# Four weighing pieces, one a step, and repeated products in the lead of the 16x8-head attention layers

### What is the reference?

```python
def _L0_xattn_ref(x, context, Wq, bq, Wk, bk, Wv, bv, Wo, bo):   # 8 x 256 queries, 8 x 512 keys
    q, k, v = heads(x @ Wq + bq), heads(context @ Wk + bk), heads(context @ Wv + bv)
    ...
    p = softmax(clamp(q @ k.T * 8 ** -0.5)); out = (p @ v) @ Wo + bo

def _L1_attn_ref(x, Wk, Wq, Wo, bo):          # 8 x 256 queries and keys
    attn = jax.nn.softmax(dot, axis=-1)
    out = jnp.einsum('bhqk,bhkd->bhqd', attn, v)

def _L3_xattn_ref(x, cross, ...):             # 8 x 256 queries, 8 x 512 keys
    scores = jnp.einsum('bhld,bhcd->bhlc', q, v) / math.sqrt(DH)
    qkv = jnp.einsum('bhlc,bhcd->bhld', jax.nn.softmax(scores, axis=-1), v)
    qkv = qkv.reshape(b, l, e)                # heads are not moved back first
```

### What was edited?

In the two layers of 512 keys (`spaced`), the weighing of a group of four heads is cut into four pieces, one key tile of all four heads in each step, issued between the step's two pairs of turned scores; the clamped layer goes from groups of two to groups of four, with 9 PT buffers where it had 5. The copies, turns and normalisations move LAG steps later. The rows' return in the last cross attention takes another step. In all three layers TensorE repeats f32 products of `first_h` into the PSUM bank of the weighing, which is free then: WARM of them after the first step's jobs, and some columns in each step of the lead part. ScalarE gets one Exp at the start of the layer.

```diff
-    WG = 2 if clamp else HG
-    NPS, NPT = 3, 5 if clamp else 8
+    spaced = NKT == 4
+    FIRST_PIECE = 6 if clamp else 5
+    PIECES = NKT if spaced else 1
+    LAG = FIRST_PIECE + PIECES - 6
+    NPS, NPT = 3, 9 if clamp else 8
+    WARM = 16 if from_ctx else 12
-    APART, BACK = (4, 6) if from_ctx else (9, 9)
+    APART, BACK = (4, 14) if from_ctx else (9, 9)
...
-                moves[H * b + 13 + 8 * i].append(("out", b, i))
-                moves[H * b + 18 + 8 * i].append(("back", b, i))
+                moves[H * b + 13 + LAG + 8 * i].append(("out", b, i))
+                moves[H * b + 16 + LAG + 8 * i].append(("back", b, i))
...
-            def weigh(first):
+            def weigh(g, piece):
...
-                pe.wait_ge(clamped if clamp else exp_ready, (first + WG) * (1 if clamp else NU))
-                for kt in range(NKT):
-                    for n in range(first, first + WG):
+                if clamp:
+                    pe.wait_ge(clamped, first + HG)
+                else:
+                    pe.wait_ge(exp_ready, NU * (first + HG - 1) + tiles[-1] // 2 + 1)
+                for kt in tiles:
+                    for n in range(first, first + HG):
...
+            def repeat(*widths):
+                rows_of = m.first_h[:].rearrange("p t d -> p (t d)")
+                for w in widths:
+                    nc.tensor.matmul(psO[:, 0, 0:w], m.first_h[:, 0], rows_of[:, 0:w], start=True, stop=True)
...
+                if n == FIRST:
+                    repeat(*([S] * WARM))
...
+                    if weighs and u == 0 and spaced:
+                        weigh(g, piece)
+                if n < 0:
+                    repeat(*((S, P) if from_ctx else (3 * P // 2,)))
+                if weighs and not spaced:
+                    weigh(g, piece)
...
+            nc.scalar.activation(warm[:], m.half[:, 0:1], ACT.Exp)
...
-                            act.wait_ge(pv_done, (n - NPT) // WG + 1)
+                            act.wait_ge(pv_done, PIECES * ((n - NPT) // HG) + (2 * u + 2 if spaced else 1))
```

More of the change, by code:

```diff
@@ L796, in layer_attention_heads8 @@
     NB, NV, NC = (3, 3, 3) if from_ctx else (4, 6, 0)
-    WG = 2 if clamp else HG
-    NPS, NPT = 3, 5 if clamp else 8
+    spaced = NKT == 4
[3 more added lines that the diff above has]
+    NPS, NPT = 3, 9 if clamp else 8
     NSU = H * SPB
     NH = B * H
+    WARM = 16 if from_ctx else 12
     LEAD, PREP, STAGE, EARLY, DVE_SPLITS = (HH + 6, 38, 7, 3, 1) if from_ctx else (HH + 10, 52, 9, 4, 3)
     LATE_V = H + 7
-    APART, BACK = (4, 6) if from_ctx else (9, 9)
+    APART, BACK = (4, 14) if from_ctx else (9, 9)
     DEPTH = 60.0
-    FIRST, LAST = -LEAD, NH + (16 if head_major else BACK + 2)
+    FIRST, LAST = -LEAD, NH + (21 if head_major else BACK + 2)
     NO = 2 if head_major else 1
@@ L821, in layer_attention_heads8 @@
         for i in range(NO):
-            jobs[H * b + 22 + 8 * i if head_major else H * (b + 1) + BACK].append(("A", b, i))
-            jobs[H * b + 23 + 8 * i if head_major else H * (b + 1) + BACK + 1].append(("O", b, i))
+            jobs[H * b + 24 + 8 * i if head_major else H * (b + 1) + BACK].append(("A", b, i))
+            jobs[H * b + 31 + 5 * i if head_major else H * (b + 1) + BACK + 1].append(("O", b, i))
         stage_at = min(at + 3 + (STAGE if at == H * b - PREP else EARLY), prep_step(b + 1) + 1) if b else FIRST
@@ L836, in layer_attention_heads8 @@
         jobs[n].sort(key=lambda job: (job[0] == "M", job[1] if n == FIRST else 0))
+        moves[n].sort(key=lambda move: move[0] == "back")
     place = {job: n for n, job in enumerate(job for n in range(FIRST, LAST) for job in jobs[n])}
@@ L860, in layer_attention_heads8 @@
         mx = sb("mx", [P, 2, TB, H])
+        warm = sb("warm", [P, 1])
         negm, mp = sb("negm", [HH, S]), sb("mp", [HH, PARTS, S], BF16)
@@ L1101, in values @@
                 await_job(dve, ("V", b, 0))
-                wait(dve, pv_done, H // WG * (b - NV + 1))
+                wait(dve, pv_done, PIECES * NG * (b - NV + 1))
                 src = psM[:, 0:NKT * D].rearrange("p (t h d) -> p t h d", t=NKT, d=DH)
@@ L1188, in _ @@
                     m.first_rows(dve)
-                if n >= 11 and (n - 11) % 8 == 0 and (n - 11) // 8 < NH // 8:
-                    normalise((n - 11) // 8)
+                at = n - LAG - 11
+                if at >= 0 and at % 8 == 0 and at // 8 < NH // 8:
+                    normalise(at // 8)
         @block.tensor
@@ L1273, in scores_turned @@
                 ins.then_inc(st_ready, 1)
-            def weigh(first):
[L1277 to L1281, removed]
-                pe.wait_ge(clamped if clamp else exp_ready, (first + WG) * (1 if clamp else NU))
-                for kt in range(NKT):
-                    for n in range(first, first + WG):
+            def weigh(g, piece):
+                b, first = g // NG, g * HG
+                if piece == 0:
+                    if g % NG == 0:
+                        await_read(pe, ("V", b, 0))
+                    wait(pe, ot_ready, g if spaced else g - 1)
+                tiles = [piece] if spaced else range(NKT)
+                if clamp:
[4 more added lines that the diff above has]
+                    for n in range(first, first + HG):
                         r = n % HG * HW
@@ L1300, in _ @@
                     run(job)
-                if n >= 7 and (n - 7) % HG == 0 and (n - 7) // HG < NH // HG:
-                    turn_group((n - 7) // HG)
+                if n == FIRST:
+                    repeat(*([S] * WARM))
+                at = n - LAG - 7
+                if at >= 0 and at % HG == 0 and at // HG < NH // HG:
+                    turn_group(at // HG)
+                at = n - FIRST_PIECE
+                g, piece = at // HG, at % HG
+                weighs = at >= 0 and g < NH // HG and piece < PIECES
                 ahead = n + LEAD
@@ L1308, in _ @@
                         scores_turned(n // H, n % H, u)
-                if n % WG == 1 and 0 <= n - WG - 1 < NH:
-                    weigh(n - WG - 1)
+                    if weighs and u == 0 and spaced:
[4 more added lines that the diff above has]
+                    weigh(g, piece)
         @block.scalar
         def _(act):
+            nc.scalar.activation(warm[:], m.half[:, 0:1], ACT.Exp)
             if bq is not None:
@@ L1346, in copy_group @@
             def copy_group(g):
-                act.wait_ge(pv_done, HG // WG * (g + 1))
+                act.wait_ge(pv_done, PIECES * (g + 1))
                 wait(act, group_turned, g - 1)
@@ L1361, in _ @@
                     read(job)
-                if n >= 6 and (n - 6) % HG == 0 and (n - 6) // HG < NH // HG:
-                    copy_group((n - 6) // HG)
+                at = n - LAG - 6 + spaced
+                copies = at >= 0 and at % HG == 0 and at // HG < NH // HG
+                if copies and not (spaced and n < NH):
+                    copy_group(at // HG)
                 if 0 <= n < NH:
                     for u in range(NU):
+                        if copies and spaced and u == 1:
+                            copy_group(at // HG)
                         i = n * NU + u
```

### What does the profiler show before the change?

The page is one execution under the profiler, slowest core; times in us unless marked ns, Lnnn a source line. Parts: engine busy times, 40 slices in busy tenths (PEclk is TensorE's granted clock), DMA queues, the critical chain, the costliest instruction groups (busy, mean ns, idle before and its releaser), DMA issues. The chain is left out here.

```text
span 2191.2 us, 36755 instructions
## 1 busy us (share of the span) xinstructions
PE 1915.1 (87%) x12191; PEld 1145.4 (52%) x12191; DVE 1467.6 (67%) x3509; ACT 1122.0 (51%) x2883; POOL 626.8 (29%) x837
## 2 busy tenths in 40 slices
PE   6879999989997788866999998887889888699996
PEld 3535454434443455545666666565666666344443
DVE  6468889745452655478766666675888787467773
ACT  4325555544331466443656664432666566267763
POOL 7453432211101542300010000733433332423312
PEclk9859999999998799988999999996999999689998
DMA  1043232089661431100000000101000000433421
GB/s 43 3 106 95 49 75 58 2 191 210 156 150 26 105 78 42 31 14 20 19 1 1 1 1 4 37 22 46 1 1 1 1 1 1 107 88 79 87 55 31
DMA packets 118056, 111.91 MB, mean 51 GB/s; under 512 B 56165, under 2 KB 93840, under 8 KB 115856
## 3 DMA queue, kind: packets, MB, share of 16 engines
q1 hardware_dynamic: 79984, 91.76, 17.4%
q0 software_dynamic: 4608, 16.78, 3.1%
q10 hardware_dynamic: 33280, 1.05, 0.7%
HBM read 93.36 MB, written 15.20 MB: 50 GB/s over the span
## 5 line engine op out<-in xcount | busy, mean ns | idle before, releaser
L1122 DVE TENSOR_REDUCE L_xattn_mx<-L_xattn_psS 128x1 f32<-128x512 f32 x512 | 326.3, 683 | 117.4 <-PE L_xattn_psS L1260 113.6
L1370 ACT ACTIVATE L_xattn_PT<-L_xattn_psT 128x512 f32<-128x512 f32 x512 | 283.2, 600 | 95.2 <-PE L_xattn_psT L1272 89.5
L741 ACT ACTIVATE L_attn_pr<-L_attn_psS,L_attn_negm 128x256 f32<-128x256 f32 (+1 forms) x512 | 221.9, 445 | 128.2 <-DVE L_attn_negm L514 93.6
L1260 PE MATMUL L_xattn_psS<-L_xattn_KR,L_xattn_QR 72*128 72x512 bf16 x512 | 212.2, 420 | 34.0 <-DMA L_xattn_QR<-L_xattn_q_parts 17.5
L514 DVE TENSOR_REDUCE L_attn_negm<-L_attn_psS 128x2 f32<-128x512 f32 x256 | 172.2, 673 | 46.6 <-PE L_attn_psS L651 46.5
L1272 PE MATMUL L_xattn_psT<-L_xattn_QR,L_xattn_KR 75*128 75x256 bf16 x1024 | 198.0, 278 | 3.8 <-ACT L_xattn_PT L1370 1.8
L1286 PE MATMUL L_xattn_psO<-L_xattn_PT,L_xattn_V 128*32 128x256 f32 x2048 | 191.0, 394 | 3.2 <-ACT L_xattn_PT L1370 1.1
L537 DVE TENSOR_SCALAR L_attn_pr<-L_attn_pr,L_attn_inv 128x256 f32<-128x256 f32 (+1 forms) x512 | 174.1, 402 | 0.1
L651 PE MATMUL L_attn_psS<-L_attn_qk 64*128 64x256 f32 x1024 | 146.5, 404 | 7.2 <-ACT L_attn_pr L741 7.1
L2292 DVE TENSOR_TENSOR L_ffn_act<-L_ffn_act,L_ffn_cwb 128x512 f32<-128x512 f32 x128 | 85.2, 689 | 100.6 <-ACT L_ffn_act L2460 76.4
L446 POOL TENSOR_TENSOR L_attn_qk<-L_attn_rotc,L_attn_rots 128x512 f32<-128x512 f32 x64 | 81.1, 1268 | 229.0 <-DVE L_attn_rots L503 149.6
(11 more groups left out here) (622 smaller groups left out, 3706.2 us busy)
## 6 DMA issues: line engine op xcount, KB each, us to landing
L_ffn_cwb<-L_ffn_weights_by_expert SPq DMA_DIRECT2D x32, 512.0 KB
L_ffn_cwb<-L_ffn_weights_by_expert POOLq DMA_DIRECT2D x32, 512.0 KB, 10.0
L_xattn_KR<-L_xattn_k_parts SPq DMA_DIRECT2D x84, 192.0 KB
L_xattn_QR<-L_xattn_q_parts SPq DMA_DIRECT2D x28, 288.0 KB
L_xattn_k_parts<-L_xattn_ks SPq DMA_DIRECT2D x48, 128.0 KB, 2.4
L_attn_QR<-L_attn_q_parts SPq DMA_DIRECT2D x14, 288.0 KB
L_attn_KR<-L_attn_k_parts SPq DMA_DIRECT2D x42, 96.0 KB
L_xattn_q_parts<-L_xattn_qs SPq DMA_DIRECT2D x48, 64.0 KB, 2.1
```

What stands on the lines that cost most here:

```text
L741: ins = nc.scalar.activation(pr[n % NPR][:, r, t, 0:width], psS[(2 * n + r) % 3][:, t, 0:width], ACT.Exp, bias=negm[:, n % 4, t, r:r + 1], ...
L1122: nc.vector.reduce_max(mx[:, b % 2, u, hd:hd + 1], psS[n % 2][:], AX.X).then_inc(s_used, 1)
L1260: ins = nc.tensor.matmul(psS[n % 2][:, i * keys:(i + 1) * keys], QR[b % NB][0:PAIR, hd, t * P:(t + 1) * P], KR[b % NB][0:PAIR, hd, :], sta ...
L1370: nc.scalar.activation(PT[n % NPT][:, 2 * u:2 * u + 2], psT[i % NPS][:], ACT.Exp).then_inc(exp_ready, 1)
```

### How long did it take before?

| | |
|---|---|
| median of 3 runs | 2194.44 us (2188.97 to 2197.4) |
| profiled execution, its span | 2193.2 us, 2191.2 us |
| TensorE busy, granted clock | 1915.1 us (87%), 0.926 |
| VectorE busy | 1467.6 us (67%) |
| ScalarE busy | 1122.0 us (51%) |

### What was predicted before the run?

VectorE was to become the bound in the clamped layer and set the leads' pace, with TensorE near its bound in the last cross attention. 15 + 10 + 16 less 2, some 39 us, gave 2155 us, 2125 to 2182 in 8 of 10 cases.

### Faster or slower?

Change in run time: +1.0%.

The changed kernel took 2245.57 us (median of six runs, 2214.12 to 2290.6) where the kernel before took 2195.92 us (six runs, 2188.97 to 2202.94). The ratio is 1.0101, 95% interval 1.007 to 1.0132, so in these runs the change made the kernel slower. That ratio rests on the three shortest runs (2214.12 to 2225.09 us), while the profiled execution, 2266.04 us with a span of 2264.1 us, is one of the longer ones, so its trace shows the loss larger than the ratio has it.

A forecast was written before the change was run, and what follows sets the result against it.

The forecast's parts named there:

- the last cross attention: Steady part: one piece a step fits under the reductions where a block left VectorE idle 1.71 us; 10 us gained.
- The strongest way to slower: Both 512-key layers: pieces cost 0.3 us more each, 51 us, leads gain nothing; near 2230 us; slower given 0.06.
- The clamped layer itself: Steady part of the clamped layer: VectorE's idle 12% over some 250 us is 30 us at most; 15 us gained.
- the 0.48 us that were counted: Clamped layer's weighing, 0.97 us a head: groups of four take about 0.48 us a step off TensorE.
- The reason given: Clamped layer: groups of four relieve TensorE, so VectorE, with two maxima, a clamp and small work, becomes the bound.
- The leads: Lead parts of three layers: repeated f32 products give full clock; 6 us each for long ones, 4 us for self attention.
- a quarter to a third: Lead parts: the share of time VectorE idles while TensorE looks busy at a granted clock of 0.50.
- The ends: Both ends: the longer lag costs about 1 us at each, the 2 us taken off the sum.

### Why was the prediction wrong?

The prediction was a gain of some 39 us, to 2155 us; the kernel became 1% slower, and 2245.57 us lies far outside the range.

The step that failed is the last cross attention. The prediction left its steady part at the full clock, where it had been, and counted 10 us gained there by spreading the weighing. In the profiled run this layer went from 272.9 to 365.7 us, because its granted clock went from 0.91 to 0.65: TensorE stood at 1.2 GHz for 142 us in one stretch and 109 us in another. A head took 3.28 us there, where the same steps at 2.4 GHz took 1.83 us. That is the main cause of the measured outcome. In the shorter runs, which left no trace, the time follows the clock at the same price: over ten runs of the changed kernel, 249 us more at the lower level go with 109 us more in all, 0.44 us for each, and 1 - 1.83 / 3.28 is 0.44. The three shortest of the first six were at the lower level for 404 to 418 us, the profiled execution before the change for 324 us; by this price that is a loss of 35 to 41 us (an estimate), and with what was gained elsewhere their spans are 21 to 32 us longer.

It is the clock and not the work that the pieces add: a piece (one key tile of four heads in each step) costs 0.16 us a step more than its share of a block (all key tiles of four heads in every fourth step) at the full clock, and yet a head took 1.83 us against 1.96 us before. With a further f32 product in 104 steps the last layer took 290.0 us in one run, less than without it in the profiled one.

That the pieces keep the clock down is borne out by the weighing of this one layer put back into blocks, which also brought its output rows back three steps earlier: the layer took 270.3 us at a clock of 0.97, and the kernel 2178.16 us, 0.9903 of the kernel before, with no long run in four. Blocks lost the clock too. After the wait for the rows of the maxima they had it back in some 10 us, and after falls in the steady part of the last layer within 5 us, in the kernel before as well. With pieces the falls of the two traces of the changed kernel lasted 142 and 109 us in one, and 38, 38 and 44 us in the other. It is not certain, as three later runs of the changed kernel, with all its pieces, took 2180.35 to 2184.03 us.

That TensorE's waits start the falls is likely and not shown. With all pieces kept, and the two waits ahead of the falls filled or moved away, one run had the last layer at a clock of 1.00 and in 257.6 us; but three of its runs, 2162.69 to 2175.67 us, were only some 10 us shorter than those three of the changed kernel in the same series, and both kernels had one long run in four.

The strongest way to slower that the prediction named, pieces that wait out the array's drain until TensorE bounds both layers again, was to cost 0.3 us a step and did not come: half of that is there, and VectorE still set the pace of the clamped layer.

The clamped layer itself came out in size as forecast: 15 us counted, 16.4 us measured, VectorE busy for 19.57 of 20 us where it had 17.58. That is partly luck. Weighing gave back 0.29 us a head (0.97 to 0.68) and not the 0.48 us that were counted. The 16.4 us hold 2.1 us of the lead, and a fall of the clock of some 30 us, with VectorE busy for 12.76 of 20 us, took back about 10 us (an estimate). The reason given was only half of it, too. Groups of four without pieces, in blocks, made that layer 343.2 us long, against 321.6 before and 305.2 in pieces, at a clock of 0.86; the clock accounts for some 21 us of the 38 us between blocks and pieces (an estimate), the rest is open.

The leads were mis-sized: 16 us counted for three, and about 4 measured (from the first maximum to the first exponential 30.6 to 28.5, 24.2 to 23.7, and 29.1 to 27.6 us). VectorE idled for 37% and 23% of the two stretches that the prediction read as a quarter to a third. The clock came up in the leads as forecast, but at their end TensorE then waits for the rows of the maxima, 2.9 and 2.5 us in the two layers of 512 keys, where before it waited 1.1 us and not at all. Their way through GpSimd had not become shorter: in the last layer, from ScalarE's first reading of the turned maxima to the issue of their DMA, it took 4.4 us before and 4.6 us after. Behind this wait, which the gain of the lead uncovered, the clock fell first in both layers. The ends cost nothing that the trace shows: from the last weighing to the end of the program it is 30.7 us in both.

The Trainium skill, page "TensorE: Matmul & The Clock Gate", section "What's actually happening", says that the lower clock is the default and that activity releases it. The traces agree in direction, with repeated products raising the clock of the leads from 0.50 to 1.00; but a TensorE shown as busy for 20.00 of 20 us stayed at 0.50 for 142 us, so that here the busy share of the profile does not tell whether the clock will rise. The same page of the Trainium skill, section "A second HAM failure mode: psum-queue depth-cycling", describes short idle times between groups of products that make the clock go back and forth; the blocks in the clamped layer, at 0.83 to 0.91 by stretches, look like that; that it is the same is not shown.

What stays open: why one run of the same program keeps the clock and another loses it, and why all six runs of the first series were above 2214 us and only one of four in the later one. The changed kernel, run again, took 2180.35 to 2184.03 us in three runs and 2256.96 us in a fourth, with mean clocks of 0.925 to 0.929 and 0.89. No trace shows one of the shorter runs of it, so how the 1% of the first series divides among the layers is not shown; only that its mean clocks, 0.906 to 0.909, lie between these.

### What carries over to other kernels?

Before a block of dense products is spread evenly over the steps, look at the granted clock of the stretch beside the busy share: here a stage with blocks had 2.4 GHz back within some 10 us of a fall, and with pieces it often took tens of us or more. Look for the waits that stand ahead of a fall, and fill them or move their consumer later; here that took a few lines and gave some 10 us between short runs, and did not keep one run of four from being long. Before a remedy is credited with the difference between two traces, run the kernel without it several times in the same series: the last layer was 108.1 us shorter in a short run with the remedy than in a long one without it. And where runs of one kernel differ by some per cent, read their clocks before their instructions.

### What did the runs show of the hardware?

- In one layer, the same instructions ran at 0.50 for 142 us and at 1.00 for more than 60 us, with TensorE shown as busy for 20.00 of 20 us in both.
- Over ten runs of one kernel, from 2179.8 to 2288.6 us of span, each further us at the lower level of the clock (worked out from span and mean clock) went with 0.44 us more in all.
- In the last layer, falls of the clock were over within 5 us in the steady part with blocks of 32 products, and lasted 38 to 142 us in two traces with pieces of 8.
- An f32 product of 128 columns added to 104 steps went with a layer of 290.0 us in one run, where the profiled run without it had 365.7 us; its ten runs still spread from 2188.43 to 2235.98 us.
- Less work for TensorE went with a lower clock: groups of four in blocks in the clamped layer cut its busy time from 304.39 to 287.58 us, and the layer was 21.6 us longer than with groups of two, at 0.86 instead of 0.94.
- A wait of 1.1 us was followed by a fall of the clock in one run, and one of 2.0 us by none in another.
